# Order of the query tiles in a refined causal attention: 3, 4, 2, 5, 1, 6, 0, 7 becomes 7, 0, 6, 1, 5, 2, 4, 3

### What does this kernel compute?

```python
scores = jnp.einsum('bhid,bhjd->bhij', q, k) * scale
kerple = -p * jnp.log1p(a * dist[None])
combined = jnp.concatenate([attn_t, kerple_t], axis=-1)      # scores and kerple, heads last
hdn = jax.nn.gelu(jnp.dot(combined, w1) + b1, approximate=False)
refined = jnp.transpose(jnp.dot(hdn, w2) + b2, (0, 3, 1, 2))
scores = jnp.where(causal, scores + kerple[None] + refined, -jnp.inf)
out = jnp.einsum('bhij,bhjd->bhid', jax.nn.softmax(scores, axis=-1), v)
return jnp.dot(out.transpose(0, 2, 1, 3).reshape(B, L, H * D), w_o)
```

### What does the change do?

The list `TILES` gives the order of the query tiles. Its new order is the old one reversed. Every pair of neighbours has again at most 9 key blocks together. Nothing else is edited; the sizes of groups, the lags and the step plan follow from the order.

```diff
-TILES = [i for m in range(NT // 2) for i in (NT // 2 - 1 - m, NT // 2 + m)]
+TILES = [i for m in range(NT // 2) for i in (NT - 1 - m, m)]
```

### What did one profiled run look like?

One profiled execution on the slowest core, in us unless ns is written; L12 is line 12 of the kernel. 1 busy time (PEld: TensorE's weight loads), 2 busy tenths in 40 slices (PEclk: granted clock), 3 DMA queues, 4 the chain that ended last, 5 costly groups with the idle time before them and its releaser, 6 DMA issues. The chain is left out here.

```text
span 2911.1 us, 34604 instructions
## 1 busy us (share of the span) xinstructions
PE 2506.9 (86%) x11485; PEld 1154.4 (40%) x11485; DVE 1829.9 (63%) x3418; ACT 1338.9 (46%) x2064; POOL 472.9 (16%) x654
## 2 busy tenths in 40 slices
PE   5999989999599967997988788879979887885998
PEld 3333353333344433434444433534344444334433
DVE  5676766777333365784755557357847555575798
ACT  3654545544144433574554627335745546271221
POOL 0000000000000033241322213232413222130000
PEclk9999999999599988998999899989989999997999
DMA  1000000000111123221212030232212120302342
GB/s 57 1 1 1 1 0 1 1 1 1 48 44 65 38 56 96 68 57 40 71 51 72 16 91 22 55 91 68 57 41 73 50 71 16 98 16 57 76 101 72
DMA packets 120968, 133.61 MB, mean 46 GB/s; under 512 B 27288, under 2 KB 93504, under 8 KB 117568
## 3 DMA queue, kind: packets, MB, share of 16 engines
q1 hardware_dynamic: 120816, 131.67, 16.7%
HBM read 50.57 MB, written 9.76 MB: 21 GB/s over the span
## 5 line engine op out<-in xcount | busy, mean ns | idle before, releaser
L1424 ACT ACTIVATE work<-work 128x1024 f32<-128x1024 f32 (+24 forms) x304 | 281.2, 932 | 511.9 <-DVE work L1509 510.8
L1509 DVE TENSOR_TENSOR work<-ps,hid_tab 128x512 f32<-128x512 f32 (+30 forms) x768 | 352.7, 510 | 206.0 <-PE ps L1355 203.8
L1469 POOL TENSOR_TENSOR arena<-arena,score_tab 128x512 f32<-128x512 f32 (+27 forms) x384 | 361.1, 942 | 590.4 <-PE ps L1355 590.4
L1355 PE MATMUL ps<-arena,kron 64*128 64x512 f32 (+24 forms) x1216 | 322.9, 611 | 117.7 <-DMA arena<-xT 75.0
L563 ACT ACTIVATE ca_p<-ca_s,exp_shift 128x1024 f32<-128x1024 f32 x256 | 271.4, 1110 | 251.7 <-PE ca_s L506 251.6
L1365 PE MATMUL ps<-work,kron 128*64 128x512 f32 (+24 forms) x1216 | 307.8, 585 | 41.8 <-DVE mx L1519 31.3
L1341 PE MATMUL ps<-kT,qs 128*128 128x512 f32 (+7 forms) x768 | 300.4, 518 | 8.4 <-DVE stage L1489 4.4
L575 DVE TENSOR_TENSOR ca_acc<-ca_acc,ca_p 128x1024 f32<-128x1024 f32 x192 | 233.1, 1214 | 72.5 <-ACT ca_p L563 65.7
L506 PE MATMUL ca_s<-qT,kT 64*128 64x512 f32 x1024 | 259.6, 627 | 3.6 <-PEq L65 3.6
L517 PE MATMUL ca_o<-ca_p,V 128*64 128x512 f32 x1024 | 247.5, 605 | 0.0
L1380 PE MATMUL ps<-ident,arena 128*128 128x128 f32 x1152 | 207.2, 307 | 33.8 <-ACT arena L1436 19.7
(11 more groups left out here) (242 smaller groups left out, 3243.7 us busy)
## 6 DMA issues: line engine op xcount, KB each, us to landing
arena<-stage SPq DMA_DIRECT2D x80, 256.0 KB, 3.5
arena<-xT SPq DMA_DIRECT2D x80, 256.0 KB, 3.5
wb<-expert_weights SPq DMA_DIRECT2D x32, 512.0 KB, 6.3
wb<-expert_weights SPq DMA_DIRECT2D x8, 1024.0 KB, 6.2
queries<-arena SPq DMA_DIRECT2D x16, 512.0 KB, 3.5
stage<-queries SPq DMA_DIRECT2D x14, 512.0 KB, 4.3
w<-L_ffn_W SPq DMA_DIRECT2D x16, 256.0 KB, 3.7
arena<-stage SPq DMA_DIRECT2D x16, 224.0 KB, 3.1
```

The costliest lines, as they stand in the source:

```text
L1355: last = nc.tensor.matmul(hp(m, a)[:, 0:groups * w].rearrange("p (g w) -> p g w", g=groups), kron1[half, :], F(n)[half, :, :], start=True, ...
L1424: nc.scalar.activation(h2, h2, ACT.Gelu).then_inc(gelu_made, 1)
L1469: last = nc.gpsimd.tensor_tensor(f, f, score_tab[:, start:start + w], op=ALU.add)
L1509: last = nc.vector.tensor_tensor(hs(n)[:, a * BANK + i * w:a * BANK + i * w + w], hp(m, a)[:, i * w:i * w + w], hid_tab[:, start:start + w ...
```

### How long did it take before?

| what | before |
|---|---|
| median of 3 runs (lowest to highest) | 2911.24 us (2909.57 to 2912.83) |
| profiled execution, its own time | 2913.18 us |
| profiled execution, its span | 2911.1 us |
| mean granted TensorE clock | 0.927 |
| busy: PE / DVE / ACT / POOL | 86% / 63% / 46% / 16% |
| second attention, sequence 1: first scores to last residual add | 1922.0 to 2641.3 us |

### What did the forecast say?

Within tiles the TensorE and VectorE step chain is full, so bare tails count. Drain -14, refills +10.5 and head +0.5 gave -3 us per sequence, -6 over both, leaned further to 2903 us, range 2886 to 2917.

### Did it help?

Change in run time: +0.53%.

The new order is slower: 2927.3 us median of 5 runs (2924.12 to 2928.56) against 2911.24 us (2909.37 to 2913.29), a ratio of 1.0053 with a 95% interval of 1.0038 to 1.0067. The profiled execution took 2927.86 us, with a span of 2925.8 us and a mean granted clock of 0.923 (0.927 before). PE is busy for 2509.0 us (2506.9 before), DVE 1825.2 (1829.9), ACT 1341.2 (1338.9): the work is the same, and the idle time between it grew.

What follows compares the result with a forecast made beforehand.

Steps and rivals of the forecast that it cites:

- its sign for each: Drain and refills: the drain at each sequence's end was to shrink, the refills behind the short tiles to grow.
- The drain: End of each sequence: tile 3 last has 4 key blocks instead of tile 7's 8, 14 us less per sequence.
- The refills: Behind short tiles: tails of 5, 6, 7 replace 4, 5, 6, one block longer each, 10.5 us more per sequence.
- the estimate of 3.5 us per block: Each refill: one more block costs 1.8 us of values and as much again of transposes and exponentials.
- The head: Sequence start: tile 7's queries are ready late, query buffer fills later, barrier at about 1922 us; costs up to 1 us.
- The sum: Whole attention: -14 + 10.5 + 0.5 = -3 us per sequence, -6 us over both.
- The path to the slower side that the prediction named: Refills: each grows about 7 us, entries delayed, clock sinking; +14 us, 2925 us; slower by over 0.2% had chance 0.18.

### Why was the prediction wrong?

The kernel was expected at 2903 us (2886 to 2917), a little faster than before, and took 2927.3 us against 2911.2. The main cause: reversing the order exchanges which tails lie bare behind which short tile, and the exchange costs more in the middle than it saves at the end. Each long tile's scores must wait for the values of the long tile before it, so behind every short tile the pipeline runs dry. A bare stretch is the time from the last hidden unit of a long tile to the first of the next long one (a refill, with a short tile in it), or to the end of the sequence (the drain). In sequence 1 the four bare stretches add up to 235.6 us in the old order and to 245.4 us in the new one, of which the refill behind tile 1 alone makes 11.8 us (60.6 us with tile 5's tail, 72.4 us with tile 6's); all else takes 483.7 and 482.5 us. In all eight profiled kernels, four orders and four edited ones, what is left of sequence 1 after its bare stretches lies between 479 and 485 us. Twice, for two sequences, the trace shows 17.3 us more attention, and the kernel is 16 us slower.

- **Where the change acts.** The prediction looked for the time in the drain at the end of each sequence and in the refills behind the short tiles. That was right, and so was its sign for each: the drain shrank and the three refills grew together.
- **The drain, put at 14 us less per sequence.** It was 6.1 us less (39.7 to 33.6). This step failed first. The estimate took off half of the values, some 4 us of transposes and 3 us of exponentials because tile 3 has half the key blocks of tile 7. The values did halve (14.2 to 7.2 us). The rest did not shrink: from the last unit's VectorE work to the first value product it took 22.0 us and takes 22.9. When the units of tile 7 end, 14 of its 32 evictions (ScalarE's copies of transposed groups, two per group) are done and 18 are left; when those of tile 3 end, none is done and all 16 (one per group) are left. The step plan puts the first transpose of tile 3 11 steps behind the last unit of its first batch, and only 9 steps of units follow that batch. Exponentials are left too: 8 of tile 7, and 9 shorter ones of tile 3. What was still outstanding counted, not the number of blocks.
- **The refills, put at 10.5 us more per sequence.** They grew by 15.9 us, and not evenly. Behind tile 0 it was 3.3 us, close to the estimate of 3.5 us per block. Behind tile 2 it was 0.8: tile 2 has enough units to cover either tail, and what is left there is the refilling itself, scores, spreading and first unit, 15 to 17 us from the last unit of tile 2. Behind tile 1 it was 11.8. The step that failed here was to price a longer tail by its own blocks. Tile 6 has 8 of its exponentials left where tile 5 had 4, and the evictions of its last groups come behind all 16 exponentials of tile 1 on ScalarE, where 11 of them stood ahead of tile 5's. ScalarE's work ahead of the values rose by 11.4 us and that part of the refill by 10.8. Moving tile 1's exponentials (and their normalization) behind those groups took 7.9 us from this refill and brought the kernel to 2917.5 us. The same move in the old order took 4.6 us from its refill behind tile 1, so the place of these exponentials makes 3.3 of the 11.8 us by which the orders differ there. With tile 6 in even batches in place of 4, 4, 5, 3 the refill was 4.1 us shorter, but the old order gained 3.5 us (behind tile 0) from the same edit.
- **The head, put at up to 1 us.** It costs nothing: 79.0 us from the end of one sequence's attention to the first scores of the next against 79.5, although the query copies do end later.
- **The sum.** Drain, refills and head, -14 + 10.5 + 0.5, should have been drain, refills and the rest, -6.1 + 15.9 - 1.2 = +8.6 us per sequence. The two large terms nearly cancelled in the prediction, so errors of 8 us in one and 5 us in the other, both to the same side, turned the sign. The path to the slower side that the prediction named, refills growing twice as much (21 us) with the clock sinking, came to 2925 us. That it lies near the measured time is in part luck, as its refills were 5 us too long and its drain 8 us too short. Its means were partly right: most of the growth sits in one refill, and the granted clock ahead of tile 6's values is lower (0.84 against 0.92), with TensorE busy 29.9 of 40.6 us against 23.6 of 29.8.
- **Not the cause.** Tile 7's units do take longer at the front (112.7 us against 107.3 at the end), but tile 3's are faster at the end (51.0 against 60.1), and an order that keeps 7 in front and puts 6 last took 2905.4 us, a ratio of 0.9987.
- **What stays open.** With tile 1's exponentials moved in both orders they are still 0.37% apart, where it was 0.53%: the refill behind tile 1 is then still 64.5 us after tile 6 and 56.0 us after tile 5. The trace shows what more ScalarE has to do ahead of tile 6's values than of tile 5's: above all the four more exponentials of tile 6 itself (5.1 us with their reads), then two table loads (2.6) and longer evictions (1.9). No run took these away one by one. The clock is open too: in the new order the move of tile 1's exponentials also raised it ahead of the values, from 0.84 to 0.95.

On the loads of ScalarE's function table the trace can be read directly. ScalarE in the refill of tile 6 (timeline of the new order):

```profile
2263.04 1.35 ACT L1436 ACTIVATE arena<-ps 128x384 f32<-128x384 f32 x3
2264.41 1.28 ACT L1428 ACT_TABLE_LOAD   x1
2265.70 0.41 ACT L1428 ACTIVATE arena<-arena,nmax 128x144 f32<-128x144 f32 x1
```

A load takes 1.28 us and the next instruction follows 0.01 us after it, so five of them cost 6.4 us of the 40.6. The Trainium skill, page "ScalarE: Activation LUTs", section "What ACT_TABLE_LOAD costs", gives 1283 ns for the load and another 1380 ns of drain, about 2.66 us for each switch to another set. By the first figure the trace agrees; the drain does not show as a gap in these rows, and the measurement decides.

### What carries over to other kernels?

When tiles of unequal size go through a software pipeline with room for two of them, do not price an order by the length of its last tile: list every stretch in which a tail has no units beside it, cut each at its real ends in the trace, and compare the sums. A stretch is set by the pair, the tail and the short tile that covers it, and the engine to look at is the one whose program holds both: here, moving work of the short tile behind that of the long one in ScalarE's program made the refill 7.9 us shorter. A drain is as long as what is still outstanding when the last unit is done, of which a short last tile may have nearly as much as a long one (here 16 evictions and 9 exponentials against 18 and 8).

### What was not expected of the hardware?

In the part of a refill ahead of the values, ScalarE was the fullest engine in all six refills of the two orders in sequence 1, with 3.9 to 6.5 us idle: busy 25.3 of 29.8 and 36.7 of 40.6 us behind tile 1, 29.0 of 33.5 and 30.6 of 35.1 us behind tile 0, although over the whole kernel it is busy for only 46%. The average hid the place where moving its work changed the time.
